# Experts over both batch rows, retention with a carried state, and sub-head attention without rotation, in an eight-core kernel

**Trace summary.** One profiled execution on the slowest core, in us unless ns is written; L12 is line 12 of the kernel. 1 busy time (PEld: TensorE's weight loads), 2 busy tenths in 40 slices (PEclk: granted clock), 3 DMA queues, 4 the chain that ended last, 5 costly groups with the idle time before them and its releaser, 6 DMA issues.

```text
span 292.5 us, 3968 instructions; the slowest of 8 cores (284.1 to 292.5 us)
## 1 busy us (share of the span) xinstructions
PE 232.7 (80%) x1290; PEld 175.9 (60%) x1290; DVE 221.0 (76%) x507; ACT 123.9 (42%) x275; POOL 112.7 (39%) x116
## 2 busy tenths in 40 slices
PE   0228599889999987899999989977998790197893
PEld 0225487678888886779787868853456430053353
DVE  2598989999863337453759967897996899998992
ACT  1466586657553012142458887744312200314311
POOL 1385938586643017200645544550003652300000
PEclk9985779999985558656579999999999998579999
DMA  6999000000000000000000000000000000000001
GB/s 145 296 344 321 38 3 0 0 2 2 2 0 1 2 0 0 0 1 2 0 0 2 0 1 3 0 0 2 0 0 1 2 0 0 0 0 1 2 1 36
DMA packets 3677, 8.88 MB, mean 30 GB/s; under 512 B 366, under 2 KB 1947, under 8 KB 3528
## 3 DMA queue, kind: packets, MB, share of 16 engines
q1 hardware_dynamic: 3656, 8.62, 9.6%
HBM read 8.36 MB, written 0.26 MB: 29 GB/s over the span
## 4 chain that ended last, share of the span: by engine, by line
PE 43%; DVE 34%; issue 10%; POOL 5%; ACT 4%; DMA 3%; SPq 1%; POOLq 0%; DVEq 0%; ACTq 0%
PE bank L91 10%; PE bank L92 7%; PE bank L93 7%; PE bank L743 4%; DVE moe_act L564 3%; PE bank L526 3%; DMA load_fc<-in_fc1T 3%; PE bank L764 2%; PE bank L765 2%; PE bank L766 2%; DVE diff_value_products L1325 2%; POOL moe_act_lo L581 1%; PE bank L744 1%; DVE diff_a L1347 1%; DVE fp_h_v L924 1%
## 5 line engine op out<-in xcount | busy, mean ns | idle before, releaser
L581 POOL TENSOR_TENSOR moe_act_lo<-moe_act,moe_act_hi 128x256 fp32r<-128x256 f32 x68 | 54.1, 807 | 61.1 <-ACT moe_act_hi L575 61.1
L91 PE MATMUL bank<-moe_xh,fc1h 128*128 128x256 f32 x136 | 46.2, 340 | 1.8 <-DVE moe_gated L556 1.4
L564 DVE SCALAR_TENSOR_TENSOR moe_act<-moe_gated,small,moe_weights 128x256 f32<-128x256 f32 x60 | 40.6, 677 | 2.6 <-ACT moe_weights L537 2.6
L92 PE MATMUL bank<-moe_xh,fc1l 128*128 128x256 f32 x136 | 42.4, 312 | 0.0
L93 PE MATMUL bank<-moe_xl,fc1h 128*128 128x256 f32 x136 | 42.3, 311 | 0.0
L543 ACT ACTIVATE moe_gelu<-bank,small 128x256 f32<-128x256 f32 x68 | 31.9, 472 | 21.6 <-PE bank L93 21.0
L1437 PE MATMUL bank<-identb 128*128 128x512 bf16 x161 | 39.5, 388 | 0.0
L556 DVE SCALAR_TENSOR_TENSOR moe_gated<-bank,small,moe_gelu 128x256 f32<-128x256 f32 x60 | 28.5, 476 | 12.6 <-ACT moe_gelu L543 12.6
L91 PEld LDWEIGHTS bank<-moe_xh,fc1h 128*128 128x128 f32 x136 | 29.9, 220 | 7.5 <-DVE moe_gated L556 3.3
L575 ACT ACTIVATE moe_act_hi<-moe_act 128x256 fp32r<-128x256 f32 x68 | 26.7, 413 | 11.1 <-DVE moe_act L564 9.4
L92 PEld LDWEIGHTS bank<-moe_xh,fc1l 128*128 128x128 f32 x136 | 30.2, 222 | 0.0
(11 more groups left out here) (240 smaller groups left out, 478.6 us busy)
## 6 DMA issues: line engine op xcount, KB each, us to landing
load_fc<-in_fc1T SPq DMA_DIRECT2D x3, 640.0 KB, 10.2
ret_decay<-in_decay SPq DMA_DIRECT2D x1, 1536.0 KB, 15.7
load_attn<-in_attnW SPq DMA_DIRECT2D x1, 960.0 KB, 15.0
load_fc<-in_fc2T SPq DMA_DIRECT2D x3, 256.0 KB, 10.9
ret_rope<-in_rope SPq DMA_DIRECT2D x1, 512.0 KB, 15.5
rope<-in_rope SPq DMA_DIRECT2D x1, 512.0 KB, 18.2
fp4w_gate_up<-in_wgu SPq DMA_DIRECT2D x1, 384.0 KB, 15.4
load_fc<-in_fc2T SPq DMA_DIRECT2D x1, 320.0 KB, 12.2
```

The lines of the kernel that those rows point to most:

```text
L91: pe.matmul(out, w_hi, x_hi, start=start, stop=False)
L92: pe.matmul(out, w_lo, x_hi, start=False, stop=False)
L564: dve.scalar_tensor_tensor(self.A[:, g % self.ACTS, :], self.T[:, e % 3, :], self.env.mult[:, e:e + 1], self.WS[:, pair % 2, e % 2 * CN:(e ...
L581: pool.tensor_tensor(self.AL[:, g % self.RING, :], self.A[:, g % self.ACTS, :], self.AH[:, g % self.RING, :].bitcast(F32), ALU.subtract).t ...
```

**Old kernel.**

- median of 3 runs: 296.58 us (291.59 to 296.74)
- the profiled execution, its own time: 294.25 us
- span of its slowest core: 292.5 us
- mean granted TensorE clock of the cores: 0.854 to 0.893
- TensorE busy, weight loads busy: 232.7 us (80%), 175.9 us (60%), 1290 instructions each
- VectorE busy: 221.0 us (76%)
- ScalarE busy: 123.9 us (42%)
- GpSimd busy: 112.7 us (39%)
- DMA: 8.88 MB

**Reference program.**

```python
# mixture of experts (blocks 1 and 3)
h = jnp.einsum('td,efd->etf', xt, fc1_w) + fc1_b[:, None, :]
xh, g = (h[..., :F], h[..., F:])
a = jax.nn.gelu(g, approximate=False) * xh * geglu_mult[:, None, :]
yexp = jnp.einsum('etf,edf->etd', a, fc2_w) + fc2_b[:, None, :]
y = jnp.einsum('etd,te->td', yexp, comb)
...
# retention (block 2)
D = jnp.where(mask[None], gam[:, None, None] ** jnp.where(mask, diff, 0)[None].astype(jnp.float32), 0.0)
scores = jnp.einsum('bhsd,bhtd->bhst', Q, K) * D[None]
Y = jnp.einsum('bhst,bhtv->bhsv', scores, V)
...
# attention among the sub-heads of one position (block 5)
q = _rotary(q)
k = _rotary(k)
...
scores = jnp.einsum('bsnd,bsmd->bsnm', q, k) / HEAD_DIM ** 0.25
aw = jax.nn.softmax(scores, axis=-1)
return jnp.einsum('bsnm,bsme->bsne', aw, v)
```

**Modification.** The two rows of a core go through the experts together: a unit is one expert over 512 columns, except that the first 7 slots of the second pass and the last 6 slots of each pass are still two units of 256 columns, one for each row. The weights of the tokens are read from PSUM; they are no longer copied to SBUF. Retention has the powers of the decay inside the rotation tables of query and key, scores four pairs of heads on 32 rows each, multiplies by a causal mask alone, and takes what block 1 needs of block 0 from one state product instead of scores. Values are centred through their weights. Queries and keys are projected with all heads in 128 columns (four products of 128x128 a row, before eight), and GpSimd's additions there move to VectorE. Sub-head attention leaves the rotation out (it cancels between sub-heads of one position), projects in one matmul from unsplit weights, and does all of its products on VectorE. The large decay table and the second rotation table are no longer loaded. The orders of all engines' programs are written anew; the diff shows TensorE's around retention.

```diff
+UNIT = namedtuple("Unit", "slot a w")
+def units_of(head, tail):
+    halves = lambda slots: [UNIT(s, a, CN) for a in (0, CN) for s in slots]
+    return halves(range(head)) + [UNIT(s, 0, TOK) for s in range(head, SLOTS - tail)] \
+        + halves(range(SLOTS - tail, SLOTS))
...
+    GATES, ACTS, RING, TS = 3, 4, 4, 6
+    TAIL, HEAD = 6, 7
...
+    def g_bank(self, g):
+        u = self.units[g]
+        return self.env.banks[g % 2][:, 0:u.w]
+    def u_bank(self, g):
+        u = self.units[g]
+        return self.env.banks[2 + g % 2][:, 0:TOK] if u.w == TOK else self.env.banks[g % 2][:, CN:]
+    def w_bank(self, g):
+        f = self.first[1]
+        pair = (4, 5) if g < f else (2, 3) if g < f + self.HEAD else (4, 6)
+        return self.env.banks[pair[self.routed(g) % 2]][:, 0:self.units[g].w]
...
-        for half, out in ((1, bank[:, 0:CN]), (0, bank[:, CN:])):
-            cols = slice(w + half * P, w + (half + 1) * P)
-            ins = product(pe, out, env.fc1h[:, cols], env.fc1l[:, cols], self.XH[:, x, :], self.XL[:, x, :])
...
+        x = slice(u.a, u.a + u.w)
+        for half, out in ((1, self.g_bank(g)), (0, self.u_bank(g))):
+            cols = slice((2 * u.slot + half) * P, (2 * u.slot + half + 1) * P)
+            ins = product(pe, out, env.fc1h[:, cols], env.fc1l[:, cols], self.XH[:, x], self.XL[:, x])
         ins.then_inc(self.gx_ready, 1)
...
-        for k in range(min(2, E - e)):
-            ins = pe.matmul(self.w_bank[:, k * CN:(k + 1) * CN], self.env.sel[:, e + k, :],
-                            self.comb3[:, c % 2, :], start=True, stop=True)
-        ins.then_inc(self.w_ready, 1)
-    def act_weights(self, act, c, e):
-        if e % 2 or e >= E:
-            return
-        pair = (E + 1) // 2 * c + e // 2
-        n = min(2, E - e) * CN
-        act.wait_ge(self.w_ready, pair + 1)
-        wait(act, self.a_done, E * c + (e - 2 if e else -1))
-        act.activation(self.WS[:, pair % 2, 0:n], self.w_bank[:, 0:n], ACT.Copy).then_inc(self.w_copied, 1)
...
+    def dve_weigh(self, dve, g):
+        u, r = self.units[g], self.routed(g)
+        if u.slot < SHARED:
+            return
         dve.wait_ge(self.gate_done, g + 1)
-        dve.wait_ge(self.w_copied, pair + 1)
+        dve.wait_ge(self.w_ready, r + 1)
         wait(dve, self.alo_done, g - self.ACTS + 1)
-        dve.scalar_tensor_tensor(self.A[:, g % self.ACTS, :], self.T[:, e % 3, :], self.env.mult[:, e:e + 1],
-                                 self.WS[:, pair % 2, e % 2 * CN:(e % 2 + 1) * CN], ALU.mult, ALU.mult)\
+        dve.scalar_tensor_tensor(self.A[:, g % self.ACTS, 0:u.w], self.T[:, r % self.TS, 0:u.w],
+                                 self.env.mult[:, u.slot:u.slot + 1], self.w_bank(g), ALU.mult, ALU.mult)\
             .then_inc(self.a_done, 1)
...
+        cols = slice(u.slot * P, (u.slot + 1) * P)
+        product(pe, self.y_banks[p][:, u.a:u.a + u.w], env.fc2h[:, cols], env.fc2l[:, cols],
+                self.AH[:, g % self.RING, 0:u.w], self.AL[:, g % self.RING, 0:u.w],
+                start=(g == self.first[p]), stop=(g == self.first[p + 1] - 1), skip=True).then_inc(self.y_step, 1)
...
-            a = ((n // 2) * 4 + k * 2 + n % 2) * P
+            a = (2 * n + k) * P
             ins = product(pe, bank[:, k * CN:(k + 1) * CN], env.awh[:, a:a + P], env.awl[:, a:a + P],
-                          self.XH[:, :], self.XL[:, :])
+                          self.XH[:, x], self.XL[:, x])
...
-        dve.tensor_tensor(self.RCS[:, n % 2, :, :].rearrange("p k n -> p (k n)"), self.p_bank[n % 2][:, :],
-                          self.env.rope0[:, t:t + 2, :].rearrange("p k n -> p (k n)"), ALU.mult)\
+        dve.tensor_tensor(self.RC[:, n, :, :].rearrange("p k n -> p (k n)"), self.p_banks[b][n][:, :],
+                          self.env.rope0[:, 2 * n:2 * n + 2, :].rearrange("p k n -> p (k n)"), ALU.mult)\
             .then_inc(self.rope_done, 1)
-    def pool_rope(self, pool, c, n):
-        pool.wait_ge(self.rope_done, 4 * c + n + 1)
-        pool.tensor_tensor(self.QK[:, c, n, :], self.RCS[:, n % 2, 0, :], self.RCS[:, n % 2, 1, :], ALU.add)\
+        dve.wait_ge(self.rope_done, u + 1)
+        dve.tensor_tensor(self.QK[:, b, n, :], self.RC[:, n, 0, :], self.RC[:, n, 1, :], ALU.add)\
             .then_inc(self.roped, 1)
...
+    def act_mask_q(self, act, b):
+        act.wait_ge(self.roped, 2 * b + 1)
+        act.activation(self.QM[:, b, 0, :], self.QK[:, b, 0, :], ACT.Copy, scale=self.env.even[:, 0:1])
+        act.activation(self.QM[:, b, 1, :], self.QK[:, b, 0, :], ACT.Copy, scale=self.env.even[:, 1:2])\
+            .then_inc(self.masked, 1)
...
-        r, a = 32 * (h % 4), h // 4
-        q, k, bank = self.QK[:, c, a, :], self.QK[:, c, 2 + a, :], self.s_bank[h % 2]
-        pe.matmul(bank[:, 0:SEQ], k[r:r + HD, 0:P], q[r:r + HD, :], start=True, stop=True)
-        pe.matmul(bank[:, SEQ:SEQ + P], k[r:r + HD, P:SEQ], q[r:r + HD, P:SEQ], start=True, stop=True)\
-            .then_inc(self.scored, 1)
...
-        wait(dve, self.valued, u - 3)
-        dve.tensor_tensor(self.SC[:, u % 4, :], self.s_bank[h % 2][:, 0:SEQ + P], self.env.decay[:, h, :],
-                          ALU.mult).then_inc(self.decayed, 1)
...
-        sc, cols = self.SC[:, u % 4, :], slice(h * HD, (h + 1) * HD)
-        y = self.m_bank[:, 0:CN].rearrange("p (t d) -> p t d", t=CT)
-        pe.matmul(y[:, 0, cols], sc[:, 0:P], self.V[:, c, 0, cols], start=True, stop=True)
-        pe.matmul(y[:, 1, cols], sc[:, P:SEQ], self.V[:, c, 0, cols], start=True, stop=False)
-        pe.matmul(y[:, 1, cols], sc[:, SEQ:SEQ + P], self.V[:, c, 1, cols], start=False, stop=True)\
-            .then_inc(self.valued, 1)
...
+    def pe_turn_k(self, pe, b):
+        pe.wait_ge(self.roped, 2 * (b + 1))
+        pe.wait_ge(self.g_done, b + 1)
+        pe.transpose(self.v_banks[b][:, 0:P], self.QK[:, b, 1, 0:P], self.env.ident).then_inc(self.k_turned, 1)
+    def act_kt(self, act, b):
+        act.wait_ge(self.k_turned, b + 1)
+        act.activation(self.KT[:, b, :], self.v_banks[b][:, 0:P], ACT.Copy).then_inc(self.kt_done, 1)
+    def pe_state(self, pe, b):
+        pe.wait_ge(self.kt_done, b + 1)
+        pe.wait_ge(self.v_done, b + 1)
+        pe.matmul(self.v_banks[b][:, P:2 * P], self.KT[:, b, :], self.V[:, b, 0, :], start=True, stop=True)\
+            .then_inc(self.state_ready, 1)
+    def dve_state(self, dve, b):
+        dve.wait_ge(self.state_ready, b + 1)
+        dve.tensor_tensor(self.SM[:, b, :], self.v_banks[b][:, P:2 * P], self.env.blocks[:, 0:P], ALU.mult)\
+            .then_inc(self.state_done, 1)
+    def pe_score(self, pe, b):
+        pe.wait_ge(self.roped, 2 * (b + 1))
+        pe.wait_ge(self.masked, b + 1)
+        if b == 0:
+            pe.wait_ge(self.moe.gate_done, self.moe.first[1])
+        else:
+            pe.wait_ge(self.causal, 4)
+        for j in range(CT):
+            for a in range(4):
+                rows, cols = slice(32 * a, 32 * a + 32), slice(j * P, (j + 1) * P)
+                ins = pe.matmul(self.s_banks[b][a][:, 2 * P * j:2 * P * (j + 1)].rearrange("p (k n) -> p k n", k=2),
+                                self.QK[rows, b, 1, cols], self.QM[rows, b, :, cols], start=True, stop=True)
+                if j == CT - 1:
+                    ins.then_inc(self.scored, 1)
+    def dve_causal(self, dve, b, a):
+        dve.wait_ge(self.scored, 4 * b + a + 1)
+        dve.tensor_tensor(self.SC[:, b, a, :, :, :].rearrange("p j k n -> p (j k) n"),
+                          self.s_banks[b][a][:, :].rearrange("p (k n) -> p k n", n=P),
+                          self.env.causal[:, 0:P].unsqueeze(1).to_broadcast([P, 4, P]), ALU.mult)\
+            .then_inc(self.causal, 1)
+    def y(self, b):
+        return self.m_banks[b][:, 0:CN].rearrange("p (t d) -> p t d", t=CT)
+    def pe_carry(self, pe, b):
+        pe.wait_ge(self.state_done, b + 1)
+        pe.wait_ge(self.ln.lo_done, b + 1)
+        pe.matmul(self.y(b)[:, 1, :], self.QK[:, b, 0, P:], self.SM[:, b, :], start=True, stop=False, skip_group_check=True)
+    def pe_value(self, pe, b, a):
+        pe.wait_ge(self.causal, 4 * b + a + 1)
+        for j in range(CT):
+            for k in range(2):
+                cols = slice((2 * a + k) * HD, (2 * a + k + 1) * HD)
+                ins = pe.matmul(self.y(b)[:, j, cols], self.SC[:, b, a, j, k, :], self.V[:, b, j, cols],
+                                start=False, stop=(a == 3 and j + k == 2), skip_group_check=True)
+        ins.then_inc(self.valued, 1)
...
-            product(pe, self.q_banks[t][:, :], self.XH[:, cols], self.XL[:, cols],
-                    env.awh[:, DIFF_QK:DIFF_QK + 4 * P], env.awl[:, DIFF_QK:DIFF_QK + 4 * P])\
+            wait(pe, self.copied, CT * (c - 1) + t + 1 if c else 0)
+            pe.matmul(self.p_banks[t][:, 0:3 * P], self.XT[:, t * P:(t + 1) * P],
+                      self.load.attn[:, DIFF_QKV:DIFF_QKV + 3 * P], start=True, stop=True)\
                 .then_inc(self.projected, 1)
```

(202 more changed lines are left out.)

1683 lines of the change are left out of this document (705 added, 978 removed).

**Effect.** Run time went down by 5.6%.

| | before | after |
|---|---|---|
| median of 4 runs | 295.37 us (291.59 to 296.74) | 277.13 us (274.86 to 279.32) |
| ratio | | 0.944, 95% interval 0.927 to 0.960 |
| span of the profiled execution | 292.5 us | 274.3 us |
| mean granted clock of the cores | 0.854 to 0.893 | 0.832 to 0.854 |

A forecast was written before the change was run, and what follows sets the result against it. Experts were taken as bound by TensorE with VectorE close behind, retention by TensorE at half clock, sub-head attention by VectorE's long multiplications; 296.6 - 10 - 12 - 8 - 1 = 266 us, range 254 to 280 us.

The forecast's parts named there:

- 10 by the experts: Experts' passes: 6 us from weight loads saved plus 4 us from the second multiplication on VectorE, together 10 us.
- 12 by retention: Retention: 208 matmul instructions become about 132, saving 18 us; 6 us given back for exposed chains; net 12 us.
- 8 by sub-head attention: Sub-head attention: all eight halves on VectorE at 1.23 us; GpSimd's part, rotation and split leave the chain, 8 us.
- 1 by tables: Table loads: one more us saved from tables not loaded.
- 46 ns for each weight load saved: Wide expert units: joining a pair saves an estimated 46 ns per matmul; 135 such matmuls in fifteen units give 6 us.
- a second multiplication that falls from 677 to 476 ns: Experts on VectorE: weights from PSUM save 12 us busy time over 60, 4 us counted as VectorE is only sometimes last.
- 18 us for 76 matmul instructions fewer: Retention on TensorE: each removed instruction of projections, scores and values costs some 240 ns at half clock, 18 us.
- gave back 6 us: Retention between the passes: both rows have few experts to hide its chains, a 6 us loss.
- The strongest way to the other side, 303 us,: Bare retention chain 25 us more, wide units' bank stalls 12 us each pass: 303 us; slower by over 2% given 0.03.

**Why the prediction came out right, and where its terms missed.**

The prediction was 266 us, with 254 to 280; measured were 277.1 us, faster as forecast and inside the range, but 18 us were won where the sum had 31 us (10 by the experts, 12 by retention, 8 by sub-head attention, 1 by tables). The main cause of the gain is the rebuilt first experts' pass, where both batch rows now go through the experts together: with retention taken out of both kernels it ends at 66.2 us instead of 88.1. Of that the width of 512 columns alone carries most: the kernel with those units cut in pairs took 289.7 us, 8 to 13 us more, and its first pass ended 9 to 12 us later. The rest of the 21.9 us (token weights read from PSUM, FP4 rounding moved out of the pass, TensorE's earlier start) was not run apart. The second pass gives 17.8 us back. So it is partly luck that the total stayed inside the range: the expert term missed a gain of 22 us in one pass and a loss of 18 us in the next, and they nearly cancel.

- **Experts, forecast 10 us, measured 4 us net on the slowest cores, 2 us at the median of the cores.** The sum priced a unit: 46 ns for each weight load saved, 6 us in all, and 4 us for a second multiplication that falls from 677 to 476 ns. Cutting the wide units cost 8 us or more. The multiplication did come down to 480 ns on average, but its median hardly moved (484 to 481 ns); what went are the 22 of 60 that took over 0.6 us, the longest of them 3.77 us beside a GpSimd instruction of 4.25 us. The step that failed took the price of a unit over both passes as if nothing else moved. Only 4 of the 15 wide units are in the second pass, which takes 87.7 us instead of 69.9 us (without retention): TensorE is busy 8.5 us longer there, at a clock of 0.73 instead of 0.82, and idle 9.3 us longer. In the same two runs the rows now leave the first pass 7 us apart (59.15 and 66.22 us), where they left it 24 us apart (64.19 and 88.14 us), so less of one row's work is left to cover the steps between the passes of the other. Up to 3.8 us of the idle time is other work on VectorE that stands ahead of the layer norm only because retention was left out. The rounding of the FP4 weights on VectorE, which lay in the first pass (49 to 61 us), now lies in the second (144 to 155 us), and with retention in place the second pass runs its first 28 us at half clock. How much each of these costs was not run. On the other side the sum left out the start: TensorE is busy 11.3 instead of 4.4 of the first 20 us, of which the sum had only 1 us for tables not loaded.
- **Retention, forecast 12 us, measured 6 to 9 us.** With the block left out, the kernel before ran 42.1 us shorter and the changed one 33.0 us. The forecast took 18 us for 76 matmul instructions fewer and gave back 6 us because the other row's experts no longer hide retention's chains of small steps. The count held: the profiles show 236 matmul instructions of retention before and 158 after. TensorE's busy time for them fell by 12.6 us on the slowest cores and by 19 us at the median of the cores, so which of the two terms was mis-sized, and by how much, is not settled; both views leave 8 to 9 us. That chains are exposed is seen: between the passes TensorE was busy 6.8 and 5.8 us of 10 us in two stretches, where the kernel before had 14.0 and 12.2 of 15 us.
- **The half clock.** I charged retention at half clock and the experts at full. In the changed kernel the half clock lasts from 78 to 134 us, 28 us of it under the experts of the second pass. With 48 dummy matmuls in the gaps the clock of 60 to 135 us rose from about 0.6 to 0.75 on the slowest core and 0.89 on the best, and the kernel took 271.6 us. So filling the gaps, which lifts the clock only in part, gives back 5.5 to 9 us of the missing gain; the rest of the 11 us between forecast and measurement is not settled.
- **Sub-head attention, forecast 8 us, measured 6 us.** The size was near, and no measurement stood behind it. I read multiplications of 3.37 and 3.60 us beside GpSimd as time to be won by taking GpSimd away. The short one of 1.23 us had GpSimd beside it too: GpSimd's product started 0.04 us later and took 3.41 us itself. With half of the products back on GpSimd, in the new order and without the rotation, the kernel took 278.35 us against 278.56 us, so GpSimd's share cost nothing there. In the old order three VectorE instructions lost some 7 us beside GpSimd, more than the 4.9 us that it spared, and whether these waits were part of the 6 us was not run. The other candidates are the rotation (eight multiplications of 0.41 us on VectorE, two additions of 1.3 us on GpSimd), the split of the normed row, and a projection of one matmul a tile in place of six. All of this is argued from the traces.
- **The strongest way to the other side, 303 us,** had a bare retention chain cost 25 us more than counted and the wide units' fewer banks stall TensorE by another 12 us in each pass (the sum of 303 us holds the 12 us only once). Retention became cheaper, and TensorE waited 1.8 us in all before the first matmuls of the wide units' gate and up products.

The Trainium skill, in "TensorE: Matmul & The Clock Gate", section "What's actually happening", says that "the default state is throttled, and activity releases the throttle". The run with filled gaps agrees with it, with 0.59 before and 0.89 after on one core. A stretch that does not agree is told in the last section.

**What to carry to other kernels.**

When two chains are merged so that each instruction does more, price the merged stretch and the stretch that used to overlap it: here the merged pass won 22 us and the next one lost 18 us. Read the granted clock of a stretch before and after a change of order: here the second pass ran its first 28 us at half clock behind gaps, and dummy matmuls in the gaps were a cheap test of that. Look at the median and the longest of a group as well as its mean: here a mean of 677 ns was a median of 484 ns and 22 of 60 instructions that ran longer. Look at more than the slowest core: a clock of 0.60 on one core stood against 0.86 to 1.00 on the other seven. A long instruction beside another engine's work is not a saving until the waiting that it stands for is added up on both engines.

**What the runs showed of the hardware.**

- A stretch in which the profile shows TensorE busy without a gap did not always get or keep the full clock. On core 0 of the changed kernel TensorE was busy all of 80 to 90 us with 55 matmuls, 32 of them retention's value products of 16 columns, and the granted clock was 0.50, the lower of its two levels (1.2 GHz), throughout. On core 2 it was busy in every microsecond from 77 to 87 us: the clock rose to 1.00 at 80 us and fell back to 0.50 while the second sixteen value products ran (82.44 to 84.92 us). Each row has the busy time of TensorE, its weight loads, VectorE, ScalarE and GpSimd, then the granted clock, third from the end:

```profile
79.00:80.00 1.00, 1.00 (x7) 1.00 (x6) 0.84 (x3) 0.45 (x2) 0.00 (x0) 0.50 0.00 0
...
82.00:83.00 1.00, 1.00 (x12) 1.00 (x11) 0.00 (x0) 0.36 (x2) 0.00 (x0) 1.00 0.00 0
...
84.00:85.00 1.00, 1.00 (x9) 0.96 (x8) 0.00 (x0) 0.05 (x1) 0.00 (x0) 0.50 0.00 0
```

  In the run with filled gaps the clock of the slowest core fell in the same way, from 1.00 to 0.50 at 82 to 83 us, while the same products ran. That the products are the cause is not shown; no run took them alone. As far as the profile's busy time tells activity, this differs from the rule quoted above, and the measurement decides.
- The wait between VectorE and GpSimd does not fall on the instruction that shares the work, but on whatever VectorE starts next: two norms of a row took 2.62 us beside a GpSimd product of 2.35 us, and 0.60 us without it. In the kernel before a multiplication of 256 columns, 484 ns at the median, took 3.77 us beside a GpSimd instruction of 4.25 us, and both ended at about 35 us. The Trainium skill, in "SBUF — State Buffer", section "SBUF: two separate sides", tells of an exclusive lock on a port pair that these two engines share, held for a whole instruction. The 2.62 us agree with such a wait, which ends with GpSimd's product (215.91 + 2.35 us) and not as a slower instruction would.
